# Window attention with product-key experts: two float16 gate parts in one matmul, half-unit banks, and one bank for key scores

## The chip, the cores and the metric

One Trainium2 chip, all 8 of its cores, each with its own eighth of the sequence and no exchange between them. The metric is the device time in microseconds of the slowest core. Four cores make a die. TensorE's granted clock is given in the rows as a share: 1.00 is 2.4 GHz and 0.50 is 1.2 GHz; a row of 0.81 lies between.

## The reference

For `x` of shape (2, 4096, 256), with a layer norm in front of each half:

```python
x = x + local_attention(layernorm(x))     # softmax over a window of 5 tokens
x = x + peer(layernorm(x))
# peer, per token:
xn = batchnorm(x) * gamma + beta
q = (xn @ w_q.T)                           # (2 halves, 8 heads, 128)
sim = q . keys                             # 64 keys per half and head
scores, idx = top_k(sim, 8)                # in each half
sc, pk = top_k(scores[0][:, None] + scores[1][None, :], 8)
indices = idx[0] * 64 + idx[1]             # of 4096 experts used
hmid = sigmoid(sc) * gelu(inputs . down[indices])
out = sum over heads and picks of hmid * up[indices]
```

## The kernel before

A core has 1024 tokens. A first stage (0 to about 240 us) computes the window attention in 128-row steps and the sums for the batch norm. Then come the experts, as **dense** products: for four groups of 256 tokens, all 4096 hidden units are computed (`hidden`, L803 to L819, then Gelu on ScalarE), multiplied by a matrix of gates that is zero where a token didn't pick an expert, and multiplied with the `up` table (`add_up`, L783 to L801). Each float32 product is three products of rounded float32 parts (high x high, high x low, low x high).

The gates are built on the chip. A tile is 128 tokens, a group two tiles (n = 0 to 7). A **unit** q (64 of them, 16 per group) is 16 tokens of a tile. Each token has 64 picks (8 heads x 8), each with a row code 0 to 127, a column code 0 to 31 and a gate. `turn_codes` transposes the codes so that two tokens stand in one column: partitions 0 to 63 hold the picks of one, 64 to 127 those of the other. For each of the PS = 8 pairs of a unit a matmul with stationary `rows_hot` (one-hot of the row code, 128 x 128) and moving `cols_gate` (one-hot of the column code times the gate, 128 x 64) sums the picks into a 128 x 64 block: 32 columns of one token, 32 of the other. `iota_cols` is shifted by -32 on the lower partitions, so that the two tokens fall in different halves. The gate is split in two float16 parts (`gate_parts`, high and low), so there are two matmuls per pair (PARTS = 2) into the same columns: 16 per unit (L830). The moving operand is read at a step of 8 float16, and the bank is written at a step of 16 floats. Gates alternate between banks 5 and 6 by unit.

The program of each engine is a loop over rounds r = -2 to 3, and in each over 16 steps. In a step of round r, TensorE does: every eighth step `choice_scores` (both halves p of a tile's key scores, 8 heads each, into banks 1 and 2); `hidden` of group r + 2, one unit; `gates` of group r + 1, one unit; `add_up` of group r, the unit before; and `turn_codes` and `group_input` (transposes of a group's input) in some steps. `hidden` ends with group 3 at round 2, so rounds 0 and 1 hold all three, round -1 the first two, round 2 the last two.

VectorE in a step does `one_hots` of the unit after next (L1320: rows_hot, cols_hot), `weigh` of the unit before (L1350: the block of `grid` times the bank of gates), `first_parts` (L1330: cols_gate), and one of eight pieces of a tile's choices, from step 2 and step 10 on: `best_keys` (the 8 best of 64 in each head, L1248), `name_keys` (their places, L1254), `best_pairs`, `name_pairs`, `pick_keys`, `weigh_keys` (on GpSimd from tile 2), `encode`. ScalarE does the Gelu (L963), rounds the weighted block for `add_up` (L983), and copies the turned codes; GpSimd takes the low part of the weighted block (L608) and of the gate (L616). SyncE streams the low parts of the tables.

All order is by counting semaphores: `gates(q)` waits for `hits_ready`, `first_ready` (VectorE, unit q) and `gated` (the bank is weighed); `choice_scores(n)` waits for `topi_ready` of tile n - 1; `weigh(q)` waits for `gate_done`.

## Time and profile before

| | |
|---|---|
| median of 3 runs | 622.78 us (622.32 to 625.17) |
| the profiled execution | 618.55 us, its span 616.7 us (slowest core) |
| spans of the eight cores | 606.9 to 616.7 us |
| TensorE matmuls, loads | 576.7 us (94%), 537.9 us (87%) |
| VectorE | 498.2 us (81%) |
| ScalarE, GpSimd | 287.2 us (47%), 257.2 us (42%) |
| DMA | 69.00 MB, 38.7% of 16 engines |

PE is TensorE's matmuls, PEld its weight loads, DVE VectorE, ACT ScalarE, POOL GpSimd. A row of a view by line or in time gives the engine, the line, the operation, the tiles written and read, their shape and the count; the time of one (in ns) or of the row (in us) follows or leads. A matmul's row lasts from its start to its end through the array, and rows overlap; how far apart the starts are is what a stream costs.

### The profile page before, as it was taken

To read this page: it belongs to the slowest core of one execution; us is meant where nothing else is said; L and a number is where in the kernel's file an instruction comes from. 1 tells how busy PE (TensorE), PEld (TensorE's weight loads), DVE (VectorE), ACT (ScalarE), POOL (GpSimd) and SP (SyncE) were. 2 spreads that over 40 slices of the span, in tenths; PEclk is the share of its full clock that TensorE was granted. 3 is DMA by queue.
4 is the path that set the end of the run, shared out by engine and by line. 5 is a ranking of instruction groups with operands and counts; after the bars stand their busy time and mean duration, and the time that the engine had idled before them with its cause. 6 is when DMAs were issued, how large, how long until landed. Compare 5 with 4: busy or idle time off the path is not lost.

```text
span 616.7 us, 12638 instructions; the slowest of 8 cores (606.9 to 616.7 us)
## 1 busy us (share of the span) xinstructions
PE 576.7 (94%) x4216; PEld 537.9 (87%) x4216; DVE 498.2 (81%) x1959; ACT 287.2 (47%) x718; POOL 257.2 (42%) x212
## 2 busy tenths in 40 slices
PE   4699699999999996978999999999999999999997
PEld 3599599989899896866989989989899899999987
DVE  3488698899999998399999989758978688886543
ACT  2389588899999873345212222213223232222132
POOL 4107376677788663085002042523323323544300
PEclk9599889999999997876888888899999999999999
DMA  6034874334543300465321423333344343323264
GB/s 181 8 92 155 248 212 138 107 117 137 153 138 104 104 1 20 118 202 181 97 86 53 125 64 106 103 112 102 93 105 109 97 120 86 87 69 99 74 170 104
DMA packets 46672, 69.00 MB, mean 112 GB/s; under 512 B 5264, under 2 KB 21648, under 8 KB 46608
## 3 DMA queue, kind: packets, MB, share of 16 engines
q1 hardware_dynamic: 46608, 68.20, 38.7%
q8 instruction: 34, 0.56, 0.4%
q14 instruction: 30, 0.25, 0.2%
HBM read 56.64 MB, written 11.53 MB: 111 GB/s over the span
## 4 chain that ended last, share of the span: by engine, by line
PE 50%; DVE 9%; issue 1%; DMA 1%; POOL 0%; ACT 0%; DVEq 0%; SPq 0%
PE bank L830 18%; PE bank L799 14%; PE bank L817 12%; PE bank L769 4%; DVE topi L1254 1%; DVE cols_gate L1330 1%; PE bank L743 1%; DMA up_lo<-up_lo_scratch 1%; DVE hot L1292 1%; DVE rows_hot L1320 1%; DVE top L1248 1%; DVE part L1300 1%; DVE besti L1276 1%; DVE cols_hot L1320 1%; DVE grid L1350 1%
## 5 line engine op out<-in xcount | busy, mean ns | idle before, releaser
L830 PE MATMUL bank<-cols_gate,rows_hot 128*128 128x64 f16 x1024 | 137.0, 304 | 2.3 <-DVE cols_gate L1330 2.1
L830 PEld LDWEIGHTS bank<-cols_gate,rows_hot 128*128 128x128 f16 x1024 | 120.2, 147 | 6.5 <-issue 2.1
L608 POOL TENSOR_TENSOR wgt_lo<-grid,wgt_hi 128x512 fp32r<-128x512 f32 x48 | 66.3, 1384 | 139.7 <-ACT wgt_hi L983 139.7
L983 ACT ACTIVATE wgt_hi<-grid 128x512 fp32r<-128x512 f32 x64 | 40.6, 634 | 135.7 <-PE bank L799 118.0
L963 ACT ACTIVATE grid<-bank 128x512 f32<-128x512 f32 x64 | 38.4, 600 | 103.7 <-PE bank L817 103.5
L1320 DVE TENSOR_TENSOR rows_hot<-iota_rows,codesT 128x1024 f16<-128x1024 f16 x64 | 51.7, 808 | 41.7 <-PE bank L830 40.1
L817 PE MATMUL bank<-ln_hi,down_hi 128*128 128x256 f32 x256 | 82.1, 321 | 1.9 <-DMA down_lo<-down_lo_scratch 1.9
L799 PE MATMUL bank<-up_hi,wgt_hi 128*128 128x256 f32 x256 | 78.1, 305 | 1.3 <-DVE xres L1311 0.9
L817 PE MATMUL bank<-ln_lo,down_hi 128*128 128x256 f32 x256 | 77.1, 301 | 0.0
L817 PE MATMUL bank<-ln_hi,down_lo 128*128 128x256 f32 x256 | 76.9, 300 | 0.0
L799 PE MATMUL bank<-up_lo,wgt_hi 128*128 128x256 f32 x256 | 72.7, 284 | 0.0
L799 PE MATMUL bank<-up_hi,wgt_lo 128*128 128x256 f32 x256 | 72.6, 284 | 0.0
L691 PE MATMUL bank<-ln_hi,wgt_lo 128*128 128x256 f32 x272 | 60.1, 305 | 9.4 <-DVE ln_lo L1157 9.2
L566 POOL TENSOR_TENSOR hot<-hot,flat 128x512 f32<-128x512 f32 x31 | 39.7, 1280 | 45.5 <-DVE flat L1147 45.5
L817 PEld LDWEIGHTS bank<-ln_hi,down_hi 128*128 128x128 f32 x256 | 55.0, 215 | 4.2 <-DMA down_lo<-down_lo_scratch 2.7
L706 PE MATMUL bank<-wgt_hi,ln_hi 128*128 128x258 f32 x272 | 56.0, 303 | 2.4 <-DVE flat L1206 2.4
L691 PEld LDWEIGHTS bank<-ln_hi,wgt_lo 128*128 128x128 f32 x272 | 45.4, 195 | 14.3 <-DVE ln_lo L1157 13.7
L817 PEld LDWEIGHTS bank<-ln_lo,down_hi 128*128 128x128 f32 x256 | 54.9, 215 | 1.4 <-issue 1.4
L817 PEld LDWEIGHTS bank<-ln_hi,down_lo 128*128 128x128 f32 x256 | 54.8, 214 | 0.0
L799 PEld LDWEIGHTS bank<-up_hi,wgt_hi 128*128 128x128 f32 x256 | 50.1, 196 | 3.3 <-DVE wgt_lo L1339 2.7
L544 POOL TENSOR_TENSOR flat<-flat 128x512 f32<-128x512 f32 x34 | 43.7, 1285 | 21.2 <-ACT flat L911 14.5
L799 PEld LDWEIGHTS bank<-up_lo,wgt_hi 128*128 128x128 f32 x256 | 49.5, 193 | 0.2 <-issue 0.2
(147 smaller groups left out, 1411.7 us busy)
## 6 DMA issues: line engine op xcount, KB each, us to landing
down_lo<-down_lo_scratch SPq DMA_DIRECT2D x64, 256.0 KB, 3.5
up_lo<-up_lo_scratch SPq DMA_DIRECT2D x64, 256.0 KB, 2.8
flat<-x_tiles SPq DMA_DIRECT2D x34, 256.0 KB, 3.1
grid<-down_t SPq DMA_DIRECT2D x16, 256.0 KB, 4.4
down_lo_scratch<-down_lo SPq DMA_DIRECT2D x16, 256.0 KB, 4.1
grid<-up_c SPq DMA_DIRECT2D x16, 256.0 KB, 4.9
up_lo_scratch<-up_lo SPq DMA_DIRECT2D x16, 256.0 KB, 3.7
flat<-w_query SPq DMA_DIRECT2D x4, 512.0 KB, 9.8
```

The lines of the kernel that those rows point to most:

```text
L544: g.tensor_tensor(xb, xb, bv_sb[:, :].unsqueeze(1).broadcast_to([P, NB, H]), ALU.add).then_inc(xb_ready, 1)
L566: g.tensor_tensor(acc_mid[:, 0, :], acc_mid[:, 0, :], l2, ALU.add).then_inc(stats_added, 1)
L608: g.tensor_tensor(wgt_lo[s_ % 2][:, :, :].rearrange(tokens, b=ST), grid[d // ST % 2][:, :, s_, :, :].rearrange("p b c t -> p c b t"), wgt_ ...
L691: last = mm(ps_g[:, m, :], w, x_, start=(t_ == 0), stop=(t_ == len(terms) - 1))
L706: last = mm(ps_v[b], x_, w, start=(t_ == 0), stop=(t_ == len(terms) - 1))
L769: last = mm(ps_sim[m][:, :], lnbT[:, c, n % 2 * P:(n % 2 + 1) * P], fold[:, c, m * 512:(m + 1) * 512], start=(c == 0), stop=(c == HC - 1))
L799: last = mm(ps_y[:, u, :], w, t_, start=(s_ == 0 and m == 0), stop=(s_ == ST - 1 and m == len(terms) - 1))
L817: last = mm(ps_hid[s_ % 2][:, c * GT:(c + 1) * GT], w, x_, start=(m == 0), stop=(m == len(terms) - 1))
L830: last = mm(by_token[:, 2 * j:2 * j + 2, :], rows_hot[s_ % 2][:, :, j], cols_gate[s_ % 2][:, m, :, j], start=(m == 0), stop=(m == PARTS - 1))
L963: a(grid[d // ST % 2][:, :, d % ST, :, :].rearrange("p b c t -> p c b t"), ps_hid[d % 2][:, :].rearrange("p (c b t) -> p c b t", c=CS, b=S ...
L983: a(wgt_hi[s_ % 2][:, :, :].rearrange(tokens, b=ST), grid[r % 2][:, :, s_, :, :].rearrange("p b c t -> p c b t"), ACT.Copy).then_inc(wgt_r ...
L1320: last = v.tensor_tensor(hits[s_ % 2][:, :, :], iota[:, :, :], codesT[u][:, a_, j:j + PS].unsqueeze(1).broadcast_to(iota.shape), ALU.is_equal)
```

## The change

Four parts.

1. **Both parts in one matmul.** `gate_parts` gets a dimension for the token of the pair and is zero outside its own partitions; `cols_gate` is 128 columns (part, token, column code), `iota_cols` and `cols_hot` are 32 columns wide instead of 64. A pair takes one matmul of 128 columns, and the high and low sums land in two halves of a bank, at a step of 8 floats.
2. **Half-unit banks.** A bank holds 4 pairs, so a unit takes two; three banks (2, 5, 6) turn. `gates(q, h)` is half a unit.
3. **Adding the low half.** ScalarE copies a bank's low half (128 x 256) to float16 (`low`, `copy_low`), and an identity matmul of 256 columns adds it to the high half (`add_low`). TensorE does `gates(q, 0)`, `add_low(2q - 1)`, `gates(q, 1)`, `add_low(2q)`; VectorE weighs half 2q first in a step and half 2q + 1 behind `first_parts`.
4. **One bank for key scores.** Bank 2 went to the gates, so `choice_scores(n, m)` is called for m = 0 at step 0 or 8 and for m = 1 four steps later (SECOND_AT), when the names of m = 0 have been found. VectorE's eight pieces are cut anew, and `round_weights` moves behind the Gelu and the copies in step 0 of a round.

```diff
-        iota_cols = sb("iota_cols", [P, 2 * HK, PS], f16)
+        iota_cols = sb("iota_cols", [P, HK, PS], f16)
+        ident16 = sb("ident16", [P, P], f16)
...
-        ps_sim = [bank[1], bank[2]]
+        ps_sim = bank[1]
-        ps_gate = [bank[5], bank[6]]
+        ps_gate = [bank[2], bank[5], bank[6]]
...
-            def choice_scores(n):
+            def choice_scores(n, m):
                 wait(pe, bt_read, n // 2 + 1)
-                wait(pe, topi_ready, UNITS * n)
+                wait(pe, topi_ready, UNITS * n + NH * m)
...
-            def gates(q):
-                wait(pe, gated, q - 1)
-                by_token = ps_gate[s_ % 2][:, :].rearrange("p (n t) -> p t n", n=HK)
-                for j in range(PS):
-                    for m in range(PARTS):
-                        last = mm(by_token[:, 2 * j:2 * j + 2, :], rows_hot[s_ % 2][:, :, j],
-                                  cols_gate[s_ % 2][:, m, :, j], start=(m == 0), stop=(m == PARTS - 1))
+            def gates(q, h):
+                n, s_ = 2 * q + h, q % ST
+                if h == 0:
+                    wait(pe, hits_ready, q + 1)
+                    wait(pe, first_ready, q + 1)
+                wait(pe, gated, n - 2)
+                by_part = ps_gate[n % 3][:, :].rearrange("p (m n t) -> p m t n", m=PARTS, n=HK)
+                for j in range(PS // 2):
+                    last = mm(by_part[:, :, 2 * j:2 * j + 2, :], rows_hot[s_ % 2][:, :, h * (PS // 2) + j],
+                              cols_gate[s_ % 2][:, :, :, h * (PS // 2) + j], start=(j == 0), stop=(j == PS // 2 - 1))
                 last.then_inc(gate_done, 1)
+            def add_low(n):
+                wait(pe, low_ready, n + 1)
+                mm(ps_gate[n % 3][:, 0:HALF * HK], ident16[:, :], low[n % 2][:, :], start=False, stop=True,
+                   skip_group_check=True
+                   ).then_inc(gate_summed, 1)
...
-                        gates(ST * (r + 1) + s_)
+                        gates(q, 0)
+                        if s_ > 0:
+                            add_low(2 * q - 1)
+                        gates(q, 1)
+                        add_low(2 * q)
...
+            def copy_low(n):
+                wait(act, gate_done, n + 1)
+                wait(act, gate_summed, n - 1)
+                a(low[n % 2][:, :], ps_gate[n % 3][:, HALF * HK:PARTS * HALF * HK], ACT.Copy).then_inc(low_ready, 1)
...
-            def weigh(q):
+            def weigh(n):
+                q, h = n // 2, n % 2
-                wait(dve, gate_done, q + 1)
+                wait(dve, gate_summed, n + 1)
...
+                    if 0 <= q < ST * GROUPS:
+                        weigh(2 * q)
                     if is_group(g):
                         one_hots(ST * g + b, 2 * g + b // TS, b)
+                    if is_group(g):
+                        first_parts(ST * g + b, 2 * g + b // TS, b)
                     if 0 <= q < ST * GROUPS:
-                        weigh(q)
+                        weigh(2 * q + 1)
...
-            choices = (lambda n: (best_keys(n, 0, range(NH)), best_keys(n, 1, range(3))),
-                       lambda n: (name_keys(n, 0), best_keys(n, 1, range(3, 5))),
-                       lambda n: (best_keys(n, 1, range(5, NH)), name_keys(n, 1)),
-                       best_pairs, name_pairs, pick_keys, weigh_keys, encode)
+            choices = (lambda n: (best_keys(n, 0), name_keys(n, 0, range(4))),
+                       lambda n: name_keys(n, 0, range(4, NH)),
+                       lambda n: (best_keys(n, 1), name_keys(n, 1, range(2))),
+                       lambda n: (name_keys(n, 1, range(2, NH)), best_pairs(n)),
+                       lambda n: (rank_pairs(n), name_pairs(n, range(4))),
+                       lambda n: (name_pairs(n, range(4, NH)), pair_places(n), pick_keys(n)),
+                       weigh_keys, encode)
```

TensorE in a step of round 0, before (the hidden units' last matmuls, the gates, the first of add_up):

```order
L817 MATMUL bank<-ln_hi,down_hi 128x256
L817 MATMUL bank<-ln_lo,down_hi 128x256
L817 MATMUL bank<-ln_hi,down_lo 128x256
L830 MATMUL bank<-cols_gate,rows_hot 128x2x32 [waits gated,first_ready,hits_ready]
L830 MATMUL bank<-cols_gate,rows_hot 128x2x32 x15
L799 MATMUL bank<-up_hi,wgt_hi 128x256 [waits up_in0,wgt_split]
```

The same place of the changed program:

```order
L824 MATMUL bank<-ln_lo,down_hi 128x256
L824 MATMUL bank<-ln_hi,down_lo 128x256
L837 MATMUL bank<-cols_gate,rows_hot 128x2x2x32 [waits gated,first_ready,hits_ready]
L837 MATMUL bank<-cols_gate,rows_hot 128x2x2x32 x3
L844 MATMUL bank<-low,ident 128x256 [waits low_ready]
L837 MATMUL bank<-cols_gate,rows_hot 128x2x2x32 [waits gated]
L837 MATMUL bank<-cols_gate,rows_hot 128x2x2x32 x3
L844 MATMUL bank<-low,ident 128x256 [waits low_ready]
L806 MATMUL bank<-up_hi,wgt_hi 128x256 [waits up_in3,wgt_split]
```

Sixteen matmuls are now eight of twice the columns, in two halves, each followed by an identity matmul that waits for ScalarE's copy.

VectorE in steps 2 and 3 of a round, before:

```order
L1320 TENSOR_TENSOR rows_hot<-iota_rows,codesT 128x1024 [waits gate_done]
L1320 TENSOR_TENSOR cols_hot<-iota_cols,codesT 128x512
L1350 TENSOR_TENSOR grid<-grid,bank 128x512 [waits gate_done]
L1330 TENSOR_TENSOR cols_gate<-cols_hot,gate_parts 128x1024 [waits hits_ready]
L1248 MAX top<-bank 128x8 [waits sim_done]
L1248 MAX top<-bank 128x8 x7
L1248 MAX top<-bank 128x8 [waits sim_done]
L1248 MAX top<-bank 128x8 x2
```

The same place of the changed program, up to the second half's scores in step 4:

```order
L1398 TENSOR_TENSOR grid<-grid,bank 128x32x8 [waits gate_summed]
L1367 TENSOR_TENSOR rows_hot<-iota_rows,codesT 128x1024 [waits gate_done]
L1367 TENSOR_TENSOR cols_hot<-iota_cols,codesT 128x256
L1377 TENSOR_TENSOR cols_gate<-cols_hot,gate_parts 128x1024 [waits hits_ready]
L1398 TENSOR_TENSOR grid<-grid,bank 128x32x8 [waits gate_summed]
L1285 MAX top<-bank 128x8 [waits sim_done]
L1285 MAX top<-bank 128x8 x7
L1292 MAX_INDEX topi<-top,bank 128x8 [waits top_ready]
L1292 MAX_INDEX topi<-top,bank 128x8 x3
```

The weighing is in two, one ahead of the one-hots and one behind the first parts, each behind a sum; and the names of a half follow its maxima, where before the second half's maxima did.

## Rows read from the trace of the kernel before

**Rows 1.** The page, busy us and share of the span of each engine.

```profile
span 616.7 us, 12638 instructions; the slowest of 8 cores (606.9 to 616.7 us)
PE 576.7 (94%) x4216; PEld 537.9 (87%) x4216; DVE 498.2 (81%) x1959; ACT 287.2 (47%) x718; POOL 257.2 (42%) x212
```

**Rows 2.** Busy time by stretch: PE, PEld, DVE, ACT, POOL, clock, DMA share, GB/s.

```profile
275.00:285.00 10.00, 7.40 (x35) 6.71 (x34) 9.05 (x55) 5.85 (x15) 4.52 (x4) 0.50 0.57 173
285.00:326.00 41.00, 39.53 (x256) 33.74 (x256) 39.45 (x145) 8.15 (x21) 7.21 (x8) 0.81 0.36 109
326.00:361.00 35.00, 35.00 (x249) 32.18 (x249) 33.83 (x117) 7.70 (x19) 4.54 (x4) 0.81 0.32 91
405.00:537.00 132.00, 132.00 (x1053) 127.05 (x1052) 107.56 (x344) 36.56 (x78) 43.76 (x34) 1.00 0.37 101
```

**Rows 3.** TensorE's waits between 285 and 600 us.

```profile
PE bank L830 <- DVE cols_gate L1330: 2.1, 3, 0.9
```

**Rows 4.** TensorE in order of time, clock 0.81 (start, us, instructions, xcount).

```profile
303.22 0.30 PE L817 MATMUL bank<-ln_lo,down_hi 128*128 128x256 f32 x1
303.36 0.30 PE L817 MATMUL bank<-ln_hi,down_lo 128*128 128x256 f32 x1
303.50 2.14 PE L830 MATMUL bank<-cols_gate,rows_hot 128*128 128x64 f16 x16
```

**Rows 5.** TensorE in order of time, clock 1.00.

```profile
452.71 0.28 PE L817 MATMUL bank<-ln_lo,down_hi 128*128 128x256 f32 x1
452.83 0.28 PE L817 MATMUL bank<-ln_hi,down_lo 128*128 128x256 f32 x1
452.95 2.15 PE L830 MATMUL bank<-cols_gate,rows_hot 128*128 128x64 f16 x16
```

**Rows 6.** Weight loads in order of time, at two places.

```profile
292.30 0.20 PEld L830 LDWEIGHTS bank<-cols_gate,rows_hot 128*128 128x128 f16 x2 [1.80 <-DVE cols_hot L1320]
...
246.70 1.43 PEld L743 LDWEIGHTS bank<-flat 128*128 128x128 f32 x12
```

**Rows 7.** Matmuls and loads by line, 300 to 320 us, then 450 to 470 us.

```profile
L830 PE MATMUL bank<-cols_gate,rows_hot 128*128 128x64 f16 x88 | 11.8, 303 | 0.6 <-DVE cols_gate L1330 0.4 <-issue 0.2
L830 PEld LDWEIGHTS bank<-cols_gate,rows_hot 128*128 128x128 f16 x87 | 10.3, 147 | 1.1 <-issue 1.0
L817 PEld LDWEIGHTS bank<-ln_hi,down_lo 128*128 128x128 f32 x20 | 4.4, 220 | 0.0
...
L830 PE MATMUL bank<-cols_gate,rows_hot 128*128 128x64 f16 x78 | 10.5, 303 | 0.0
L817 PE MATMUL bank<-ln_lo,down_hi 128*128 128x256 f32 x16 | 4.5, 282 | 0.0
```

**Rows 8.** ScalarE's copy of 128x256 from a bank, 200 to 240 us.

```profile
L904 ACT ACTIVATE flat<-bank 128x256 f32<-128x256 f32 x7 | 2.7, 389 | 0.6 <-PE bank L712 0.6
```

**Rows 9.** VectorE by line, 285 to 324 us, then one 256-element row.

```profile
L1350 DVE TENSOR_TENSOR grid<-grid,bank 128x512 f32<-128x512 f32 x7 | 4.8, 679 | 0.0
L1320 DVE TENSOR_TENSOR cols_hot<-iota_cols,codesT 128x512 f16<-128x512 f16 x9 | 3.8, 417 | 0.0
...
L1147 DVE TENSOR_SCALAR flat<-flat,mv,rstd 128x256 f32<-128x256 f32 x18 | 6.6, 409 | 0.3
```

**Rows 10.** Ahead of unit 0, in time: scores of tile 0, VectorE, input transposes.

```profile
255.29 4.49 PE L769 MATMUL bank<-fold,lnbT 128*128 128x512 f32 x8
...
257.78 1.15 DVE L1248 MAX8 top<-bank 128x8 f32<-128x64 f32 x8 [5.69 <-PE bank L769]
...
264.34 1.39 DVE L1269 TENSOR_TENSOR pair<-top 128x512 f32<-128x512 f32 x1
...
277.66 1.53 DVE L1248 MAX8 top<-bank 128x8 f32<-128x64 f32 x11
...
284.37 0.67 DVE L1269 TENSOR_TENSOR pair<-top 128x512 f32<-128x512 f32 x1
...
279.79 1.11 PE L676 MATMUL bank<-ident,lnb 128*128 128x128 f32 x4 [1.09 <-ACT gate_parts L1015]
```

More of the change, by code:

```diff
@@ L141, in window_attention_peer_kernel @@
         codesT = [sb(f"codesT{i}", [P, 2, P // 2], f16) for i in range(2)]
-        gateT = [sb(f"gateT{i}", [P, P // 2]) for i in range(2)]
-        gate_parts = [sb(f"gate_parts{i}", [P, PARTS, P // 2], f16) for i in range(2)]
+        gateT = [sb(f"gateT{i}", [P, 2, P // 2]) for i in range(2)]
+        gate_parts = [sb(f"gate_parts{i}", [P, PARTS, 2, P // 2], f16) for i in range(2)]
         rows_hot = [sb(f"rows_hot{i}", [P, P, PS], f16) for i in range(2)]
-        cols_hot = [sb(f"cols_hot{i}", [P, 2 * HK, PS], f16) for i in range(2)]
-        cols_gate = [sb(f"cols_gate{i}", [P, PARTS, 2 * HK, PS], f16) for i in range(2)]
+        cols_hot = [sb(f"cols_hot{i}", [P, HK, PS], f16) for i in range(2)]
+        cols_gate = [sb(f"cols_gate{i}", [P, PARTS * 2, HK, PS], f16) for i in range(2)]
+        low = [sb(f"low{i}", [P, HALF * HK], f16) for i in range(2)]
         early = ExitStack()
@@ L326, in window_attention_peer_kernel @@
         gate_done = sem("gate_done")
+        low_ready = sem("low_ready")
+        gate_summed = sem("gate_summed")
         gated = sem("gated")
@@ L759, in last_two_sums @@
                 last.then_inc(stat_done, 1)
-            def choice_scores(n):
+            def choice_scores(n, m):
                 wait(pe, bt_read, n // 2 + 1)
-                wait(pe, topi_ready, UNITS * n)
-                if n == 0:
+                wait(pe, topi_ready, UNITS * n + NH * m)
+                if n == 0 and m == 0:
                     pe.wait_ge(fold_copied, 4)
-                for m in range(2):
-                    for c in range(HC):
-                        last = mm(ps_sim[m][:, :], lnbT[:, c, n % 2 * P:(n % 2 + 1) * P], fold[:, c, m * 512:(m + 1) * 512],
-                                  start=(c == 0), stop=(c == HC - 1))
-                    last.then_inc(sim_done, 1)
+                for c in range(HC):
+                    last = mm(ps_sim[:, :], lnbT[:, c, n % 2 * P:(n % 2 + 1) * P], fold[:, c, m * 512:(m + 1) * 512],
+                              start=(c == 0), stop=(c == HC - 1))
+                last.then_inc(sim_done, 1)
             def turn_codes(n):
@@ L1317, in one_hots @@
                     wait(dve, ct_read, n + 1)
-                wait(dve, gate_done, q - 1)
+                wait(dve, gate_done, 2 * (q - 1))
                 for hits, iota, a_ in ((rows_hot, iota_rows, 0), (cols_hot, iota_cols, 1)):
```

92 lines of the change are left out of this document (54 added, 38 removed).

## Prediction

> **What bounds the kernel now.** I read the page's busy shares first, then a table of stretches, then TensorE's waits, then the order of time at two stretches of different clock. TensorE matmuls cover 94% of the span and VectorE 81%; ScalarE (47%) and GpSimd (42%) have room [rows 1]. The table by stretches shows why the mean is not enough [rows 2]. From 292 us (unit 0) to 584 us (after unit 63) TensorE has gates to do, and it is busy all the time: 35.00 of 35, 132.00 of 132. In round -1 (285 to 361 us) VectorE is nearly full too (39.45 of 41, 33.83 of 35); afterwards it has a fifth to spare (107.56 of 132). Ahead of that, from 257.8 to 292 us, VectorE's choices for tiles 0 and 1 set the pace and TensorE has gaps (7.40 of 10). TensorE waited for the one-hots only 2.1 us in all of 285 to 600 us [rows 3]. So what the change does to TensorE's instruction stream counts one for one in rounds 0 to 2 (48 units), partly in round -1 (16 units), and what it does to VectorE's chain counts ahead of unit 0.
>
> **What one gate matmul costs.** The 16 matmuls of a unit take 2.14 us at clock 0.81 and 2.15 at 1.00, of which the last one's 0.30 is its own latency: 15 steps in 1.85, 0.123 us each, at either clock [rows 4, 5]. A 256-column matmul beside it goes from 0.133 us apart to 0.12 when the clock rises. So the gate's step is not TensorE's own pace. Two things could set it: the load of 128 stationary columns (rows_hot, read at a step of eight float16), or the 64 moving columns (cols_gate, the same step, written to the bank at a step of 16). The change halves the number of loads and keeps the number of moving columns (16 x 64 = 8 x 128), so everything hangs on which it is.
>
> Three readings speak for the columns. (1) After an idle time two float16 loads begin and end within 0.20 us [rows 6]; one takes 0.147 from start to end [rows 7], so the second is done 0.05 after the first, and a load can't be what takes 0.122. Where a stream is bound by loads, under the one-column matmuls of the sums, 12 loads take 1.43 us, 0.11 each with rows of 0.19 [rows 6]. (2) The gate's load row is short (147 ns), the float32 one takes 220 [rows 7]. (3) A 64-column gate matmul lasts 303 ns from start to end at both clocks, longer than a 256-column one at clock 1.00 (282) [rows 7]: its own stream is long. Against: the load and the columns run together, and a part of the 0.122 may be theirs in common.
>
> So a 128-column matmul costs between 0.122 (nothing for the columns) and 0.244 us (all for the columns). I take 0.23: nearly all goes by column, and some 0.01 is paid once per matmul.
>
> The Trainium skill, "SBUF — State Buffer", section "Door 1: The DMA port swizzle", says that SBUF is read by 16-byte lines and that an access wants two hits in a line to run at full rate; the gate's moving columns lie exactly 16 bytes apart, so each opens a line. By that rule the price is all by column, 0.244 us. This speaks against the change, and the trace agrees so far: 0.123 us for 64 columns at either clock.
>
> **The parts.** *TensorE, per unit.* Out: 16 steps of 0.122 = 1.95 us. In: 8 steps of 0.23 = 1.84, and two identity matmuls of 256 columns, each like the 256-column steps of rows 4 and 5 (0.12 to 0.133), together 0.25. Net +0.14 us (from -0.72 to +0.25), over 64 units **+9 us** (-46 to +16).
>
> *The identity matmul's wait.* The copy of half 2q starts when its four matmuls are done and takes about the 0.39 us of ScalarE's 128x256 copy from a bank [rows 8]. Behind TensorE's last matmul of the half lie 0.30 (latency), 0.39, and 0.1 for two hand-overs: 0.8. In between TensorE has one identity matmul and the other half, 0.12 + 4 x 0.23 = 1.04. No wait; at 0.122 per matmul the cover would be 0.6 and it would wait 0.2 per unit. Gelu stands ahead of the copy on ScalarE (0.6 us behind the hidden units' last matmul) and is over as the first half ends. Copies add 128 x 0.39 = 50 us to an engine busy 47% of the time: nothing. In round 0 and later round_weights and gelu wait behind them for 0.8 us at most, and their readers come a step later.
>
> *VectorE, per unit.* One 128x512 weighing of 0.68 becomes two of 128x256 (a 256-element row is 0.41 [rows 9]), +0.14; cols_hot shrinks from 512 to 256 elements (0.42 now [rows 9]), -0.1 to -0.2 by the same row. Even: 0. But half 2q+1 is summed by TensorE only in the next step, behind hidden units and the first half of the next gates, so VectorE now stands in front of its second weighing until then. Behind it wait the step's choices; nothing that TensorE needs within that step, since one-hots and first parts are made ahead of it. 0 where VectorE has room.
>
> *Half the key scores later.* One bank means that scores of p=1 are made after the names of p=0 are found, and VectorE can do nothing of that tile meanwhile. Tile 0 now: from 257.78 to the pairs at 264.34, 6.6 us [rows 10]. Then: 8 maxima 1.1, 8 names 1.6, a wait for half of the scores (half of the 4.49 us of their eight rows, and a load: 2.5 [rows 10]), 1.1, 1.6: 7.9, **+1.4**. Tile 1 now: 277.66 to 284.37, 6.7 us with 0.6 for ln_lo. Its p=1 scores come at step 12, ahead of the group's input transposes, whose rounding and low part are on VectorE's path too: after p=0 (2.7) it waits for half the scores (2.3 at clock 0.81, 3.5 at 0.50, where this stretch lies [rows 2]), transposes (0.7 to 1.1 [rows 10]), a 0.60 us copy and hand-overs 0.2, then 0.6 and 2.7: 9.8 to 11.4, +3.1 to +4.7; I take **+4**. VectorE is the chain there, so all of it moves unit 0. In round -1, with VectorE full, step 4 of each tile works thus: TensorE may score only when the names are there, then does 2.1 of scores, 1.6 of hidden units and 1.4 until the half is summed; VectorE has 2.2 of work ahead of that weighing and stands 2.9. TensorE's own longer units hide about half of it: 2 x 1.5 = **+3**. In rounds 0 and 1 add_up (1.6) covers the same wait: 0.
>
> *The rest.* GpSimd's gate subtraction grows from 64 to 128 elements, 8 times, a step ahead of its reader; its constants are finished before TensorE's first products are: 0. DMAs don't change.
>
> Sum: 9 + 1.4 + 4 + 3 = 17.4, rounded **+18 us** on the profiled execution's 618.6, whose own place is 4.2 below the median of the runs, 622.8. Predicted median **641 us**. Its own range: price per matmul 0.212 to 0.244 gives 0 to +16, the chain ahead of unit 0 +4 to +7, round -1 +1 to +6: 628 to 651.
>
> **Rivals.**
> - *The load sets the step* (0.15). If a pair costs 0.122 whatever its columns, a unit falls to 0.98 + 0.25 + 0.2 of wait = 1.43, -0.52 in each of the 48 units of rounds 0 to 2, -25; round -1 stays with VectorE, 0, and the front +5.4 and +2 remain: -18, **605 us**. For it: TensorE begins each load just as it begins a matmul, and 0.123 could be 128 loads of nearly 1 ns. Against: the three readings above. The Trainium skill, "TensorE: Matmul & The Clock Gate", section "Back-to-back issue gap", gives N/2.4 + 2.5 ns, 56 ns for 128 columns; by it columns would stay hidden and this rival would hold, but for 64 columns it gives 29 ns, and the trace shows 303 ns rows that don't shorten with the clock.
> - *Load and columns in turn* (0.13). 0.06 for the load and 0.06 for 64 columns, one after the other, would make 0.18 per pair: 1.44 + 0.25 = 1.69, -0.26 in 48 units, -12.5, with +7.4 of chain: -5, **618 us**. For it: 0.05 of the load rows; against: loads overlap matmuls elsewhere in this trace.
> - *VectorE's second weighing becomes the bound* (0.06). If in round -1 VectorE is late enough that each step's stand in front of the second weighing is handed to TensorE through the third bank, that is 1 us in 16 steps and 0.1 in 48, +21 on top: **661 us**. It decides if VectorE's step (4.0 us mean in round -1) and its stand together exceed TensorE's step of 3.7; the one step of slack in the banks speaks against.
> - That the change doesn't do what it says: the order of TensorE shows four, one, four, one where there were 16, so no.
>
> **How the numbers follow.** Forecast 0.66, rivals 0.15, 0.13, 0.06. About 0.5%, 3 us, is what a measurement of this kernel can tell from no change. Slower: 0.66 + 0.06 = 0.72. Of the 0.13 case, -5 with 5 either way, 0.07 is faster and 0.06 the same; with the load case faster is 0.22. Range 608 to 652: it leaves out the load case and the last rival, 0.2.
>
> **What would show it.** Gate matmuls of the profile after at 0.21 to 0.24 us apart (0.12: the load rival; 0.18: in turn), the same at both clocks; identity matmuls 0.12 to 0.14 behind them with no idle ahead; two copy rows of about 0.39 per unit on ScalarE; VectorE waiting 2 to 3 us on the second scores of tile 0 and 4 to 5 on tile 1; unit 0's first gate near 296 us; in rounds 0 to 2 TensorE still without idle. The forecast is wrong if the steps are below 0.2, or if TensorE shows idle of over 0.1 us per unit in rounds 0 to 2.

## The result, and the profile after

The changed kernel takes 649.88 us (median) against 622.17 for the kernel before in the same session: ratio **1.045** (95% interval 1.0423 to 1.0477), slower by 28 us. Ratios here and below leave out single executions in which one die stood at a lower clock and took some per cent longer. The forecast was 641 us, in a range of 608 to 652. Its profiled execution took 655.73 us, 6 more than the median: its slowest core, 2, and core 3 stand at a clock of 0.81 through most of the gates until about 448 us, as four cores do in the profiled execution of before. First the page's busy shares, then the stretches of [rows 2], cut alike:

```profile
span 653.9 us, 12202 instructions; the slowest of 8 cores (641.0 to 653.9 us)
PE 594.4 (91%) x3832; PEld 505.1 (77%) x3832; DVE 513.2 (78%) x2023; ACT 334.8 (51%) x846; POOL 256.5 (39%) x217
```

```profile
285.00:326.00 41.00, 34.74 (x180) 25.59 (x179) 33.32 (x139) 14.10 (x34) 6.72 (x6) 0.77 0.30 92
326.00:361.00 35.00, 31.78 (x161) 22.70 (x160) 28.49 (x104) 11.94 (x32) 3.42 (x3) 0.78 0.22 69
405.00:537.00 132.00, 129.21 (x808) 106.05 (x808) 108.83 (x345) 50.53 (x119) 41.81 (x31) 0.92 0.31 98
```

TensorE has fewer instructions and more busy time, and in round -1 it is no longer full (31.78 of 35, before 35.00). TensorE in order of time at clock 1.00, against the 2.15 us of [rows 5]:

```profile
502.01 0.28 PE L824 MATMUL bank<-ln_hi,down_lo 128*128 128x256 f32 x1
502.13 1.14 PE L837 MATMUL bank<-cols_gate,rows_hot 128*128 128x128 f16 x4
503.08 0.29 PE L844 MATMUL bank<-low,ident 128*128 128x256 f16 x1
503.21 1.09 PE L837 MATMUL bank<-cols_gate,rows_hot 128*128 128x128 f16 x4
504.12 0.29 PE L844 MATMUL bank<-low,ident 128*128 128x256 f16 x1
504.17 0.37 PE L806 MATMUL bank<-up_hi,wgt_hi 128*128 128x256 f32 x1
```

From the first gate to add_up is 2.04 us. Before it is 1.90, from the 452.95 us of [rows 5] to this row:

```profile
454.85 0.37 PE L799 MATMUL bank<-up_hi,wgt_hi 128*128 128x256 f32 x1
```

That is +0.14 per unit. Three groups give the new prices; a gate row lasts 413 ns where it lasted 303:

```profile
L837 PE MATMUL bank<-cols_gate,rows_hot 128*128 128x128 f16 x512 | 138.9, 413 | 7.7 <-DVE cols_gate L1377 3.9
L1398 DVE TENSOR_TENSOR grid<-grid,bank 128x256 f32<-128x256 f32 x128 | 52.8, 415 | 60.3 <-PE bank L844 58.8
L1039 ACT ACTIVATE low<-bank 128x256 f16<-128x256 f32 x128 | 48.6, 383 | 68.8 <-PE bank L837 68.4
```

The waits between 240 and 620 us, those that are new or grew (total, times, longest):

```profile
DVE grid L1398 <- PE bank L844: 55.0, 43, 5.1
...
DVE top L1285 <- PE bank L776: 7.0, 2, 4.8
...
PE bank L776 <- DVE topi L1292: 5.5, 5, 2.0
DVE ln_lo L1260 <- ACT ln_hi L961: 5.4, 1, 5.4
PE bank L844 <- ACT low L1039: 5.2, 5, 2.5
...
PE bank L837 <- DVE grid L1398: 3.7, 6, 1.2
```

**Where the time went** on TensorE, in five stretches: from the sums' first matmul to the first gate, and from there by the last gate of units 15, 31, 47 and 63. The first three columns lie between the medians of these moments over all eight cores. They mix two clocks: before, four of the eight cores stand at 0.81 up to about 407 us, after only two. The last column is the difference between cores that never stand at 0.81 (four before, six after), by the medians of each stretch:

| stretch | before | after | difference | without cores at 0.81 |
|---|---|---|---|---|
| ahead of unit 0 | 54.2 | 57.7 | +3.5 | +4.7 |
| round -1 | 62.3 | 74.5 | +12.2 | +13.0 |
| round 0 | 84.9 | 91.6 | +6.7 | +8.9 |
| round 1 | 85.0 | 87.8 | +2.8 | +2.9 |
| round 2 | 57.2 | 63.1 | +5.9 | +6.2 |

Round 0 differs most between the two columns: before, it takes 82.6 us on the cores at 1.00 and 87.2 on those at 0.81. By whole spans the change costs 34 us on the cores at 1.00 (609.4 to 643.5) and 35 on those at 0.81 (616.3 to 651.8), more than the 28 of the two medians, as the kernel before has more cores at 0.81 in its profiled execution.

Round 1 is nearly the price of the gates alone (0.3 us of it is waiting for `grid`). The other rounds hold the waits, and one of them is in no part of the forecast. It stands in step 12 of rounds -1 and 0; here all engines around it, in order of time:

```profile
357.97 1.10 PE L837 MATMUL bank<-cols_gate,rows_hot 128*128 128x128 f16 x4
358.18 0.42 DVE L1398 TENSOR_TENSOR grid<-grid,bank 128x256 f32<-128x256 f32 x1 [5.12 <-PE bank L844]
358.52 0.68 DVE L1260 TENSOR_TENSOR ln_lo<-bank,ln_hi 128x512 fp32r<-128x512 f32 x1
...
359.24 1.02 ACT L974 ACTIVATE lnbT<-bank,bs 128x256 f32<-128x256 f32 x2 [3.16 <-DVE ln_lo L1260]
360.15 0.59 ACT L986 ACTIVATE grid<-bank 128x512 f32<-128x512 f32 x1
...
360.62 0.66 ACT L1039 ACTIVATE low<-bank 128x256 f16<-128x256 f32 x2
...
361.07 0.31 PE L844 MATMUL bank<-low,ident 128*128 128x256 f16 x1 [2.00 <-ACT low L1039]
...
361.87 0.42 PE L824 MATMUL bank<-ln_hi,down_hi 128*128 128x256 f32 x1
362.08 0.41 PE L824 MATMUL bank<-ln_lo,down_hi 128*128 128x256 f32 x1
```

Read it backwards. The identity matmul waits for the copy; on ScalarE the copy is queued behind the scaled copy of the group's input (L974); that waits for VectorE's ln_lo, which is queued behind VectorE's second weighing, which stood 5.1 us for TensorE. The four engines pass one wait round. And the last rows show what it drags along: 256-column matmuls 0.21 us apart, where they were 0.13 before the wait. Busy time by engine and the granted clock (third number from the end) of the slowest core in the stretches after TensorE's waits:

```profile
313.50:316.90 3.40, 2.86 (x5) 1.34 (x5) 2.21 (x7) 0.00 (x0) 0.00 (x0) 0.50 0.00 0
351.10:354.50 3.40, 3.15 (x4) 1.41 (x5) 1.92 (x5) 0.00 (x0) 0.00 (x0) 0.50 0.03 5
361.30:364.70 3.40, 3.40 (x17) 3.04 (x17) 1.92 (x4) 0.60 (x1) 0.00 (x0) 0.50 0.00 0
453.50:456.90 3.40, 3.40 (x18) 3.40 (x18) 2.03 (x4) 0.63 (x1) 0.68 (x2) 0.50 0.00 0
572.90:576.30 3.40, 3.40 (x18) 3.35 (x17) 2.68 (x6) 0.38 (x1) 0.00 (x0) 0.51 0.01 2
```

Each of these follows one of the new waits (for topi, topi, low, low and grid), and in none of these places did the kernel before go to 0.50: on its slowest core it stands at 0.81 or 1.00 from 285 us to its last matmuls (three of its other cores have one stretch of 3.4 us at 0.50, just behind the first gate). About 15 matmuls at 0.214 us in place of 0.12 cost an estimated 1.4 us. Round 2 shows this price by itself: all eight cores wait 2.8 us for `grid` there, five go to 0.50 for 3.4 us behind it and take 63.4 to 63.6 us, and three stay at 1.00 and take 62.0. So not each wait is followed by a low clock. Of the 40 waits of this size on the eight cores 30 are.

An account of the stretches, as an estimate, for the cores that never stand at 0.81. Round 2: 16 x 0.15 = 2.4 for the gates, 3.0 of waiting (2.8 for `grid`, 0.2 for `low`), less the 0.9 that the kernel before waits there, and 1.4 for the clock: 5.9, measured 6.2. Round 0: 2.4, 3.7 of waiting for `low` and 0.4 for `grid`, 1.4 for the clock: 7.9, measured 8.9. Round -1: 2.4; 3.0 of waiting for topi, 2.0 for `low` and 1.7 to 2.2 for `grid`, less about 2 of waits that were there before; and 10 to 14 us at 0.50 where before had at most 3.4, some 3 to 4 us: 10 to 12, measured 13.0. One to three us in rounds -1 and 0 stay without a cause here.

### The profile page after: what moved, and what is told of

It reads as the page before. It is cut to its first block, busy times and chain, and to the rows that moved or that the text cites. A ratio compares the mean times of both kernels' runs of the same rounds, so it can differ in the third digit from the quotient of the medians.

```text
span 653.9 us, 12202 instructions; the slowest of 8 cores (641.0 to 653.9 us)
## 1 busy us (share of the span) xinstructions
PE 594.4 (91%) x3832; PEld 505.1 (77%) x3832; DVE 513.2 (78%) x2023; ACT 334.8 (51%) x846; POOL 256.5 (39%) x217
## 4 chain that ended last, share of the span: by engine, by line
PE 41%; DVE 19%; issue 2%; ACT 1%; POOL 1%; DVEq 0%; ACTq 0%
PE bank L806 13%; PE bank L837 12%; PE bank L824 9%; PE bank L776 4%; DVE rows_hot L1367 2%; DVE grid L1398 2%; DVE topi L1292 2%; DVE cols_gate L1377 2%; DVE cols_hot L1367 2%; PE bank L844 2%; DVE top L1285 1%; DVE besti L1319 1%; DVE part L1347 1%; DVE best L1312 1%; PE bank L751 1%
## 5 line engine op out<-in xcount | busy, mean ns | idle before, releaser
L837 PE MATMUL bank<-cols_gate,rows_hot 128*128 128x128 f16 x512 | 138.9, 413 | 7.7 <-DVE cols_gate L1377 3.9
L1398 DVE TENSOR_TENSOR grid<-grid,bank 128x256 f32<-128x256 f32 x128 | 52.8, 415 | 60.3 <-PE bank L844 58.8
L837 PEld LDWEIGHTS bank<-cols_gate,rows_hot 128*128 128x128 f16 x512 | 68.2, 148 | 40.3 <-DVE cols_hot L1367 4.9
L824 PE MATMUL bank<-ln_hi,down_hi 128*128 128x256 f32 x256 | 83.8, 327 | 1.5 <-DMA down_lo<-down_lo_scratch 1.4
L1039 ACT ACTIVATE low<-bank 128x256 f16<-128x256 f32 x128 | 48.6, 383 | 68.8 <-PE bank L837 68.4
L806 PE MATMUL bank<-up_hi,wgt_hi 128*128 128x256 f32 x256 | 79.5, 310 | 1.3 <-DVE xres L1358 1.2
L806 PE MATMUL bank<-up_hi,wgt_lo 128*128 128x256 f32 x256 | 74.2, 290 | 0.0
L699 PE MATMUL bank<-ln_hi,wgt_lo 128*128 128x256 f32 x272 | 61.1, 308 | 10.6 <-DVE ln_lo L1195 10.3
L1377 DVE TENSOR_TENSOR cols_gate<-cols_hot,gate_parts 128x1024 f16<-128x1024 f16 x64 | 56.9, 888 | 2.8
```

The lines of the kernel that those rows point to most:

```text
L699: last = mm(ps_g[:, m, :], w, x_, start=(t_ == 0), stop=(t_ == len(terms) - 1))
L806: last = mm(ps_y[:, u, :], w, t_, start=(s_ == 0 and m == 0), stop=(s_ == ST - 1 and m == len(terms) - 1))
L824: last = mm(ps_hid[s_ % 2][:, c * GT:(c + 1) * GT], w, x_, start=(m == 0), stop=(m == len(terms) - 1))
L837: last = mm(by_part[:, :, 2 * j:2 * j + 2, :], rows_hot[s_ % 2][:, :, h * (PS // 2) + j], cols_gate[s_ % 2][:, :, :, h * (PS // 2) + j], s ...
L1039: a(low[n % 2][:, :], ps_gate[n % 3][:, HALF * HK:PARTS * HALF * HK], ACT.Copy).then_inc(low_ready, 1)
L1377: v.tensor_tensor(cols_gate[s_ % 2][:, :, :, :], cols_hot[s_ % 2][:, :, :].unsqueeze(1).broadcast_to(shape), gate_parts[u][:, :, :, :].rea ...
```

## The experiments

They ran on two chips, on both of which the kernel before takes 612 to 613 us: there every core's mean clock is 0.96 to 0.98. In the profiled execution of before, four of the cores are at 0.92 to 0.93 and 4 to 10 us longer than the others. Ratios go against the kernel before on the same chip; for a single run its time stands without one. Four theories on the gate's price came first: the load (**L**), the columns in the bank (**P**, theory B in the expectations: their step in PSUM), the moving columns in SBUF (**M**: their step of eight float16), and a price per matmul.

**e1_dense_bank.** The kernel before, bank written side by side:

```diff
-                by_token = ps_gate[s_ % 2][:, :].rearrange("p (n t) -> p t n", n=HK)
+                by_token = ps_gate[s_ % 2][:, :].rearrange("p (t n) -> p t n", n=HK)
```

> The kernel before, with each gate matmul's 64 columns written to 64 neighbouring floats of the bank (VectorE's weighing reads the bank at a step instead). Theory M (the moving columns in SBUF, 16 bytes apart, set the matmul's step): nothing changes, gate matmuls 0.122 us apart, time within 0.5% of before. Theory B (writes to the bank at a step set it): the step falls to 0.06 to 0.08 us, a unit's sixteen from 1.95 to about 1.1, and in rounds 0 to 2 (48 units) 48 x 0.8 = 38 us go as far as VectorE allows, at least 15. Theory L (the 128 stationary columns, also at a step, set it): 0.122 as well.

Measured 614.29 us, ratio 1.0024 (1.0011 to 1.0037), gates still 0.122 us apart. The step in the bank is not the price at 64 columns. The Trainium skill, "PSUM — Partial Sum Buffer", section "Specifications (TRN2)", says that any non-contiguous access pattern there slows matmuls significantly; this run shows no such cost while something slower sets the pace, and e2, which still writes at a step of 16 floats, shows none at 0.06 us.

**e2_dense_moving.** The kernel before, 64 neighbouring float16 as the moving operand. They are not the columns of the pair, so this kernel leaves out the right gates:

```diff
-                                  cols_gate[s_ % 2][:, m, :, j], start=(m == 0), stop=(m == PARTS - 1))
+                                  cols_gate[s_ % 2][:, m, PS * j:PS * (j + 1), :].rearrange("p n j -> p (n j)"), start=(m == 0), stop=(m == PARTS - 1))
```

> The kernel before, with each gate matmul reading 64 neighbouring float16 as moving columns (not the columns of its pair, so the gates are wrong: this leaves the meaning of the gates out, for the time alone). Theory M: the step falls from 0.122 to 0.06 to 0.08 us, a unit from 1.95 to about 1.1, 15 to 38 us less in all, VectorE then the bound. Theory B: 0.122, no change. Theory L: 0.122, no change.

Measured 592.57 us, ratio 0.9666 (0.9649 to 0.9684). TensorE in order of time and its wait:

```profile
453.33 1.17 PE L830 MATMUL bank<-cols_gate,rows_hot 128*128 128x64 f16 x16
```

```profile
PE bank L830 <- DVE cols_gate L1330: 26.9, 26, 3.5
```

Sixteen matmuls in 1.17 us where it was 2.15: (1.17 - 0.25) / 15 = 0.06 each. **Theory M is shown**, with nothing changed but which elements are read; the load of 128 columns fits into 0.06, so the load rival is dead. The clock agrees: where it stands at 0.50, e1's steps stay at 0.122 us, and those of e2 go from 0.060 to 0.107. TensorE now waits for VectorE, which is full in rounds -1 to 1 (93.17 of 95 us in the longest stretch I read).

**e3_no_low** and **e4_no_low_64.** The changed kernel without copies and identity matmuls; the second with 64 columns in each matmul as well:

```diff
-                        if s_ > 0:
-                            add_low(2 * q - 1)
-                        add_low(2 * q)
...
-                        copy_low(2 * (ST * (r + 1) + s_))
-                        copy_low(2 * (ST * (r + 1) + s_) + 1)
-                wait(dve, gate_summed, n + 1)
+                wait(dve, gate_done, n + 1)
```

In e4 besides:

```diff
-                    last = mm(by_part[:, :, 2 * j:2 * j + 2, :], rows_hot[s_ % 2][:, :, h * (PS // 2) + j],
-                              cols_gate[s_ % 2][:, :, :, h * (PS // 2) + j], start=(j == 0), stop=(j == PS // 2 - 1))
+                    last = mm(by_part[:, 0, 2 * j:2 * j + 2, :], rows_hot[s_ % 2][:, :, h * (PS // 2) + j],
+                              cols_gate[s_ % 2][:, 0:2, :, h * (PS // 2) + j], start=(j == 0), stop=(j == PS // 2 - 1))
```

> The changed kernel without the low part's copy and identity matmul (the low sums are made and left unused; VectorE weighs when the half's four matmuls are done). If the identity matmuls cost what I forecast, 0.25 us per unit, and one of the new waits hangs on them (TensorE behind ScalarE's copies, 5 us in step 12 of two rounds), the time falls by 16 + 5 = 21 us to about 629; if their price is only the waits, by 5. Gate matmuls stay 0.234 us apart.

> As e3, and each gate matmul moves only the 64 columns of the high part (eight matmuls and eight loads per unit; the low part of the gates is left out). By column (M or B): 0.122 us apart again, a unit 0.98 instead of 1.87, so up to 0.9 x 48 = 43 us below e3 in rounds 0 to 2 unless VectorE, 81% busy, becomes the bound, which I expect to leave some 20. By load or pair (L): also 0.122, but then 0.234 for 128 columns would need a second cause; 0.18 would speak for load and columns in turn.

e3: 627.55 us, gates 0.234 apart. e4: 612.27 us, 0.122 apart, 15 us less than e3 where 20 were expected: its TensorE waits 26 us for `grid`. Each is one run. Half the columns, the same loads and the same number of matmuls: half the price. It goes by column, 0.0019 us each at a step of 16 bytes. Taking away the low half's sum gives 21 us against e9 (648.87): its matmuls are an estimated 64 x 0.26 = 17 us, and the rest is what it made TensorE wait, less new waits for VectorE.

**e5_act_order.** The scaled copy of the input behind the two copies of `low`:

```diff
-                        group_scaled(r + 3)
...
+                    if is_group(r + 3) and s_ == INPUT_AT:
+                        group_scaled(r + 3)
```

> The changed kernel with one move on ScalarE: in step 12 the scaled copy of the group's input (lnbT, which waits for VectorE's ln_lo) goes behind the step's two copies of the low half. Theory (a): the 2.4 and 2.9 us that TensorE stood in front of an identity matmul in step 12 of rounds -1 and 0 come from that queue; they go, 4 to 5 us less than the changed kernel (ratio to before about 1.037). Rival (b): VectorE is the bound there anyway and the wait moves to the key scores or the gates: under 1.5 us less (ratio 1.043 to 1.045).

Measured 643.1 us, ratio 1.0498 (1.0476 to 1.0519), against 648.87 and 1.0583 of e9, which ran on the other of the two chips: 5.2 us less by the ratios, 5.8 by the times, where 4 to 5 were expected. The ratio that was expected was drawn from the first session, and missed. The waits for `low` fall from 5.2 us (5.9 in e9) to 1.4, and in the two places the clock stays at 1.00:

```profile
360.00:364.00 4.00, 4.00 (x26) 3.07 (x24) 3.94 (x18) 1.75 (x4) 0.00 (x0) 1.00 0.43 131
450.00:456.00 6.00, 6.00 (x41) 5.00 (x41) 5.57 (x22) 2.80 (x6) 2.24 (x2) 1.00 0.45 137
```

So the wait of step 12 is shown, and that the lower clock there was its consequence: with the wait the stretches at 0.50 go too. That holds on all cores: in e9 seven of the eight go to 0.50 behind the first of the two waits (at 356 to 361 us) and all eight behind the second (442 to 446); in e5 none stands at 0.50 between 355 and 553 us.

**e6_one_bank.** The kernel before, with only part 4 of the change:

```diff
-        ps_sim = [bank[1], bank[2]]
+        ps_sim = bank[1]
...
-                wait(pe, topi_ready, UNITS * n)
+                wait(pe, topi_ready, UNITS * n + NH * m)
```

> The kernel before with only the key scores' part of the change: one bank, second half scored four steps later, VectorE's pieces cut as in the change; gates, banks 5 and 6 and the weighing as before. My forecast for this part: 5.4 us ahead of unit 0 and 3 in round -1, +8 us, ratio 1.013. Rival (a): most of what the change lost in round -1 (12 us against 5 forecast) is this part: +13 to +16, ratio 1.021 to 1.026. Rival (b): it costs only ahead of unit 0, +4, and round -1 is lost to the late second weighing: ratio 1.007.

Measured 630.62 us, ratio 1.0286 (1.0265 to 1.0308): **+18 us**, above the forecast's own 8 and above every rival that was set down for this run, and half of what the whole change costs on these chips (36 us, e9). By stretches against e1, whose time is that of before: +4.4 ahead of unit 0, +8.5 in round -1, +1.4 in round 0. Its slowest core waits 5.0 us for topi in round -1 (longest 2.9) and 0.9 for cols_gate, besides 4.5 ahead of the first gate, and stands at 0.50 behind them.

**e7_j_major.** The kernel before with columns of a pair kept as neighbours, computing everything:

```diff
-        cols_gate = [sb(f"cols_gate{i}", [P, PARTS, 2 * HK, PS], f16) for i in range(2)]
+        cols_gate = [sb(f"cols_gate{i}", [P, PARTS, PS, 2 * HK], f16) for i in range(2)]
...
-                                gate_parts[u][:, :, j:j + PS].unsqueeze(2).broadcast_to(shape),
+                                gate_parts[u][:, :, j:j + PS].unsqueeze(3).broadcast_to(shape),
```

> The kernel before with cols_hot and cols_gate laid out pair by pair, so that the 64 moving columns are neighbours in SBUF and the numbers are right; VectorE's two instructions then take the code and the gate as an operand that stays the same along the inner run. TensorE: 0.06 us apart as in e2. If VectorE's two instructions keep their 0.42 and 0.68 us, 20 us faster as e2 (ratio 0.967). If they fall to one element per cycle (0.6 and 1.15 by the row of 0.68 for 512 float32), +0.65 us in 64 units on an engine that e2 showed at 98%: 592 + 35 = 627 to 635, ratio 1.005 to 1.02.

Measured 641.45 us, ratio 1.045 (1.0422 to 1.0478). The gate step is 0.06, but VectorE's operand now stands still along the inner run, and the time missed the worst that was expected (1.02). Groups by line, 300 to 322 us, where GpSimd is idle:

```profile
L1330 DVE TENSOR_TENSOR cols_gate<-cols_hot,gate_parts 128x1024 f16<-128x1024 f16 x5 | 6.1, 1219 | 0.0
L1320 DVE TENSOR_TENSOR cols_hot<-iota_cols,codesT 128x512 f16<-128x512 f16 x5 | 3.4, 686 | 0.0
```

0.69 and 1.22 us for what took 0.42 and 0.68: +0.8 us per unit, 52 us in 64, on the engine that e2 had made the bound.

**e8_af_dense.** The changed kernel, 128 neighbouring float16 moving, which again leaves out the right gates; the copy of the low half scales down by 256:

```diff
-                              cols_gate[s_ % 2][:, :, :, h * (PS // 2) + j], start=(j == 0), stop=(j == PS // 2 - 1))
+                              cols_gate[s_ % 2][:, :, :, :].rearrange("p a n j -> p (a n j)")[:, P * (h * (PS // 2) + j):P * (h * (PS // 2) + j + 1)], start=(j == 0), stop=(j == PS // 2 - 1))
```

> The changed kernel with each gate matmul reading 128 neighbouring float16 (not its pair's columns, so the gates are wrong; the copy of the low half scales down so that float16 holds it). By column in SBUF: 0.06 to 0.07 us apart instead of 0.234. Then a unit of TensorE costs 0.55 + 0.25 + a wait of about 0.4 for the copy (too little cover), 1.2, and VectorE is the bound: 600 to 615 on a chip where before takes 613 to 622, ratio 0.98 to 1.0, above e2's 0.967 by the chain ahead of unit 0 and round -1, so that even with free columns the change would lose to e2.

Measured 625.45 us, ratio 1.0203 (1.0181 to 1.0225). Both were expected lower (0.06 to 0.07 us for the step, 600 to 615 us). The step is 0.109 us for 128 columns, 0.85 ns each, above the 0.47 of a 256-column matmul; it doubles to 0.21 where the clock is 0.50. Whether the step in the bank has a part in it wasn't tried. Even with the gates' price halved the change loses 12 us.

**e9_change_again.** The change itself beside e10 and e11.

> The changed kernel once more, on the chip of the other experiments, where TensorE's granted clock stays at 1.00 through the gates. All theories: the losses are VectorE's chain and columns read at a step, neither of which goes with TensorE's clock, while the kernel before gains from the clock; so the same 27 to 31 us on 612, ratio 1.045 to 1.051.

Measured 648.87 us, ratio 1.0583 (1.056 to 1.0605). The changed kernel takes about the same time as in the first session (649.88), the kernel before 9 us less: **+36 us**, where the first session shows +28. There six of the changed kernel's twelve recorded executions (648.1 to 649.6 us) have no core under 0.95, and in the one execution of before whose cores are known four are at 0.92 to 0.93. Core against core at the same clock, the change costs 34 and 35 us there too. Why the clock is lower on some cores of one session was not tried.

**e10_both_orders.** e5, and the sum of half 2q - 1 ahead of the gates of unit q:

```diff
+                        if s_ > 0:
+                            add_low(2 * q - 1)
                         gates(q, 0)
-                        if s_ > 0:
-                            add_low(2 * q - 1)
```

> e5 and one more move: the identity matmul of half 2q - 1 goes ahead of the first half of the next gates instead of behind it, so VectorE's second weighing of a step can begin 0.94 us earlier. Theory (a), the third rival of the prediction: VectorE's stand in front of the second weighing is what TensorE pays for later (it waited 6.4 us on the weighing and 5.8 on the names in e5); then 3 to 8 us below e5. Theory (b): VectorE's stand is covered, and the waits come from the one bank of scores: within 1.5 us of e5.

Measured 641.48 us, ratio 1.0452 (1.0416 to 1.0487). That is 1.6 us less than e5 by the times and 2.8 by the ratios, with intervals that overlap: not told apart, so it settles neither of the two theories.

**e11_pairs.** The kernel before, pair-major like e7, but the column code and the gate are stored twice side by side, so that VectorE's inner run is two moving elements:

```diff
-        gate_parts = [sb(f"gate_parts{i}", [P, PARTS, P // 2], f16) for i in range(2)]
+        gate_parts = [sb(f"gate_parts{i}", [P, PARTS, P // 2, 2], f16) for i in range(2)]
...
+                for m in range(PARTS):
+                    last = v.tensor_tensor(cols_gate[s_ % 2][:, m, :, :].rearrange("p j (n t) -> p j n t", t=2),
+                                           cols_hot[s_ % 2][:, :, :].rearrange("p j (n t) -> p j n t", t=2),
+                                           gate_parts[u][:, m, j:j + PS, :].unsqueeze(2).broadcast_to([P, PS, HK, 2]), ALU.mult)
```

> The kernel before with the moving columns as neighbours (as e7), but the column codes and gate parts stored twice over (ScalarE and GpSimd write each value into two neighbouring places), so that VectorE's operands have inner runs of two neighbouring float16; cols_gate in two instructions, one per part. If VectorE's slow instructions of e7 (859 and 1407 ns) came from the operand that stays the same along the inner run, cols_hot is back near 420 ns and cols_gate at 2 x 420: e2's gain less 0.15 us in 64 units, ratio 0.975 to 0.985, faster than before and than the change. If they came from the layout itself, ratio 1.03 to 1.05 as e7.

Measured 589.45 us, ratio **0.9612** (0.9596 to 0.9629): everything is computed, and it beats both kernels, by more than expected (0.975 to 0.985). Gates are 0.06 us apart, and cols_gate in round -1 takes VectorE 0.42 us for each 512 elements, so 0.83 for the two where it was 0.68 for 1024. VectorE is the bound now. That this run is 3 us below e2, though VectorE does more in it, has no explanation here. Busy time in stretches of rounds -1 and 0:

```profile
292.00:353.00 61.00, 44.45 (x433) 38.96 (x432) 59.24 (x218) 13.21 (x36) 4.86 (x5) 1.00 0.35 103
353.00:428.00 75.00, 67.40 (x630) 61.89 (x628) 73.50 (x236) 23.74 (x54) 30.03 (x21) 1.00 0.35 109
```

**e12_quads.** The kernel before with two blocks of four pairs, so that moving columns lie 8 bytes apart:

```diff
-        cols_gate = [sb(f"cols_gate{i}", [P, PARTS, 2 * HK, PS], f16) for i in range(2)]
+        cols_gate = [sb(f"cols_gate{i}", [P, PARTS, 2, 2 * HK, PS // 2], f16) for i in range(2)]
...
-                                  cols_gate[s_ % 2][:, m, :, j], start=(m == 0), stop=(m == PARTS - 1))
+                                  cols_gate[s_ % 2][:, m, j // 4, :, j % 4], start=(m == 0), stop=(m == PARTS - 1))
```

> The kernel before with its 64 columns read at a step of four float16 (8 bytes) in place of eight: one-hot columns and first parts are kept in two blocks of four pairs, the first parts in two instructions of 512 elements, and nothing is doubled. Everything is computed. If the price of the gate matmul is set by how far apart its moving columns lie in such a way that two of them in 16 bytes are enough, the gate step falls from 0.122 to 0.060 us, as with neighbouring columns (e2_dense_moving, e11_pairs). If it is set by the distance itself, in proportion, it falls to about 0.09 or stays at 0.122. VectorE's inner runs are four float16: cols_hot of 512 elements at 417 ns (as with eight) to 624 (as with two, e11_pairs), cols_gate 2 x 342 to 2 x 527. At the short step and the low VectorE prices: VectorE, which is the bound in e11_pairs (59.2 of 61 us in round -1, 73.5 of 75 in round 0), saves up to 0.58 us per unit against it in some 48 units: about 565 to 575 us on a kernel before of 613, ratio 0.93. At the short step and VectorE's high prices: as e11_pairs, 0.961. At a step of 0.122: between 1.00 and 1.02.

Measured 594.91 us, ratio 0.9702 (0.9685 to 0.9718). TensorE in order of time:

```profile
454.21 1.19 PE L830 MATMUL bank<-cols_gate,rows_hot 128*128 128x64 f16 x16 [1.01 <-issue]
```

Sixteen in 1.19 us: at 8 bytes the price is gone wholly, so it is not in proportion to the distance. The Trainium skill, "SBUF — State Buffer", section "Door 1: The DMA port swizzle", asks for two hits in each 16-byte line; 16 bytes, 8 bytes and side by side (0.122, 0.061, 0.060 us) come out as that says. The time expected for the short step with the low price (565 to 575 us) was missed: a VectorE row of 512 elements costs 0.42 us, not half of 0.68, so two cost 0.84.

## Why the prediction was right, and where not

The direction and the main mechanism were right: the gate's step goes by column, and the matmuls of the low half are all extra. The size was right by luck in part. At the same clock the change costs 34 to 36 us and not the forecast's 18; that the two medians lie 28 apart, and 649.88 within the range, comes with the cores at 0.81, of which the kernel before has more. By the cores without 0.81 the 35.7 us of the five stretches are 9.6 for the gates (forecast 9), 4.7 ahead of unit 0 (5.4), 10.6 more in round -1 (3) and 10.8 more in rounds 0 to 2 (nothing). Term by term, by the forecast's own steps:

- *Gate matmul 0.23 us.* Measured 0.234, at clock 1.00 and 0.81 alike. Right, and e2, e4 and e12 show the cause: the step of the moving columns in SBUF, which the forecast left open beside their step in the bank. The load rival (0.15) and the rival of load and columns in turn (0.13) are refuted by e2.
- *TensorE +0.14 per unit, +9 in all.* Measured 2.04 against 1.90 us, and by round 1 (+2.8, of which 0.3 is waiting) 0.15 to 0.16 per unit: 9.6. Right.
- *The copies.* 383 ns, forecast 0.39. "No wait" held in 59 of the 64 units. **The step that failed is "Gelu stands ahead of the copy"**: of ScalarE's queue it looked at the Gelu alone, and left out the scaled copy of the input (step 12), itself behind VectorE's second weighing. I had VectorE's stand there, but found "nothing that TensorE needs within that step" behind it, and ln_lo is just that. 5.2 us of waiting on the slowest core, and an estimated 2.8 for the clock behind the two long ones.
- *Ahead of unit 0: +5.4.* On the slowest cores, tile 0 takes 8.0 us from maxima to pairs (forecast 7.9), tile 1 11.8 (forecast 9.8 to 11.4), as VectorE in order of time shows, against [rows 10]:

```profile
257.95 1.15 DVE L1285 MAX8 top<-bank 128x8 f32<-128x64 f32 x8 [4.77 <-PE bank L776]
...
263.11 1.15 DVE L1285 MAX8 top<-bank 128x8 f32<-128x64 f32 x8 [2.21 <-PE bank L776]
...
265.98 1.60 DVE L1307 TENSOR_TENSOR pair<-top 128x512 f32<-128x512 f32 x1
...
278.30 1.15 DVE L1285 MAX8 top<-bank 128x8 f32<-128x64 f32 x8
...
286.65 0.69 DVE L1260 TENSOR_TENSOR ln_lo<-bank,ln_hi 128x512 fp32r<-128x512 f32 x1 [5.42 <-ACT ln_hi L961]
287.26 1.14 DVE L1285 MAX8 top<-bank 128x8 f32<-128x64 f32 x8
...
290.12 1.22 DVE L1307 TENSOR_TENSOR pair<-top 128x512 f32<-128x512 f32 x1
```

  The two make 6.5, but unit 0 came only 3.4 later, counted from the sums' first matmul: 1 us each was won back ahead of tile 0's maxima, between the tiles, and behind tile 1's pairs.
- *Round -1: +3 for the scores.* **The term of the sum that was mis-sized most.** Alone, the one bank costs 8.5 us in this round (e6). The forecast let TensorE's longer units hide half of VectorE's stand, and counted no wait of TensorE's for the names and no lower clock. Both came: 2.8 us for topi on the slowest core, and stretches at 0.50 behind them; and on the cores at 1.00 another 1.7 to 2.2 us for `grid`.
- *Third bank covers VectorE's lateness.* Nearly, on the slowest core: 3.7 us for `grid` in all, 2.7 of it in round 2, with another stretch at 0.50 (about 5 us on the cores at 1.00). The rival of 661 us did not come, but a piece of it did. One of the forecast's own signs for being wrong, over 0.1 us of idle per unit in rounds 0 to 2, was met: 3.0 us in round 0, 0.3 in round 1 and 2.9 in round 2, 0.13 per unit.

## What to carry to other kernels

Ask how far apart the moving columns of a short matmul lie before you merge matmuls: at 16 bytes each column cost four times a column of a long matmul, and merging saves none of that, while a layout that puts two columns into 16 bytes halved it for all 1024 matmuls. On a kernel whose tensor engine is never idle, ask for each new wait whether a stretch at a lower clock follows: here 3.4 us at 0.50 cost 1.4 us, about as much as the wait, behind three quarters of the long ones. And when an engine gets a new duty, list everything queued ahead of it in every step, the rare ones (here step 12) first: a wait goes round through the queues of four engines.

## What was not expected of the hardware

- **A wait can bring a lower clock after it, but not each does, and waits are not the only cause.** Of the changed kernel's 40 waits of 1.2 to 2.5 us, 30 were followed by a stretch at 0.50, and e5, which removes two of the waits, removes both stretches. But of the 98 waits of over 1.15 us on e2's eight cores only 20 were, and e1, which has no wait of over 0.9 us behind its first gate, shows 17 such stretches. On its core 4 one began right behind 4 us of gate matmuls without a gap (in order of time, then by stretch with the clock as third number from the end):

```profile
526.13 4.08 PE L830 MATMUL bank<-cols_gate,rows_hot 128*128 128x64 f16 x32
...
530.40:533.80 3.40, 3.40 (x23) 3.31 (x22) 3.19 (x8) 0.64 (x1) 0.54 (x1) 0.50 0.02 4
```

  So what the other waits would save at the clock is not shown.
- **VectorE stands while GpSimd works.** In e2, in order of time:

```profile
406.64 1.28 POOL L608 TENSOR_TENSOR wgt_lo<-grid,wgt_hi 128x512 fp32r<-128x512 f32 x1 [4.00 <-ACT wgt_hi L983]
406.80 1.67 DVE L1320 TENSOR_TENSOR rows_hot<-iota_rows,codesT 128x1024 f16<-128x1024 f16 x1
408.39 0.41 DVE L1320 TENSOR_TENSOR cols_hot<-iota_cols,codesT 128x512 f16<-128x512 f16 x1
```

  rows_hot takes 0.68 us alone and 1.67 here, ending about 0.6 after GpSimd's instruction does. So part of VectorE's busy time in rounds 0 and 1 is waiting, and its mean rows there (cols_gate 926 ns in the kernel before from 430 to 500 us, 684 in e2's round -1) are no measure of its work. The Trainium skill, "GPSIMD Engine Reference", section "1. Specifications", names contention with VectorE instructions that have two SBUF inputs; the rows agree, and weighings, with one input in a bank, keep their 678 ns throughout.
